# Moving the next input's normalisation forward and turning the probabilities by DMA in a two-layer graph kernel

## The chip, the core and the metric

The kernel runs on one core of a Trainium2 chip. The core has a matrix engine (TensorE, PE in the profile), a vector engine (DVE), a scalar engine (ACT), a general engine (GpSimd, POOL) and a queue that issues the transfers (SyncE, SP). Each of them works through its own instructions in the order in which they are written, and semaphores tie them together. The metric is the device time of one execution in microseconds (us); lower is better.

## The reference

The input `x` is 128 graphs of 64 nodes with 384 features each, and `adj` is a 64 x 64 adjacency for each graph. Cut to what matters:

```python
h = relu(layernorm(x))                                  # norm 0
q, k, v = (h @ W + b for W, b in ((Wq, bq), (Wk, bk), (Wv, bv)))      # 12 heads of 32
scores = q @ k.T / sqrt(32) + beta * adj ; scores[adj <= 0] = -9e15    # per head and graph
x = x + softmax(scores) @ v
h = relu(layernorm(x))                                  # norm 1
for r in range(2):                                      # rounds "E" and "F"
    a = softmax(h @ h.T / sqrt(384)) * adj ; attn = a / (sum(a) + 1e-10)
    ctx = (attn * upper) @ (h @ Wl.T + bl) + diag(attn) * (h @ Ws.T + bs) + (attn * lower) @ (h @ Wr.T + br)
    h = relu(layernorm(ctx) * g + beta)
x = x + h
```

Float32 accuracy is kept by splitting every matmul operand into a 16-bit high half and a 16-bit low half: each product is three matmuls (low x high, high x low, high x high).

## The kernel before, in words

One unit is four graphs, 256 node rows, held as T = 2 tiles of 128 partitions with two graphs each. There are U = 32 units. The kernel is software pipelined: one pass `body(i)` works on the attention of unit `u0 = i`, on round E of unit `uE = i - 1`, on round F of unit `uF = i - 2`, and on the output of unit `i - 3`. Passes -1 to 2 and 30 to 34 are written out; passes 3 to 29 are a hardware loop. Within a pass each engine has one fixed order of steps, and this order is what the change edits.

TensorE's order in a pass: the query and key projections QK (L388), the transposes TE of the new hidden state (L380), the value projection V (L398), the transposes TF, the round E weights of tile 0 DE (L426, L398), the scores S (L477), the similarities U (L413), the round F weights of both tiles DF (L426, L398), the transposes P of the probabilities (`flip_probabilities`, L488: 12 transposes), the transposes A of the joint attention (`flip_attention`, L443), the round E weights of tile 1 DE, the product of probabilities and values O (`attend`, L499: 72 matmuls of 128 x 128 weights by 33 columns), and the contexts CF and CE (L458). The eight banks of PSUM are handed out in turn by the list `FILLS`; `wait_bank` makes TensorE wait until the last reader of a bank's former content is done.

The probabilities before: DVE scales and masks the scores (L1001) and takes the row maxima (L1007), POOL subtracts them (`subtract_max`, L828), ACT takes the exponential in float32 in place in `s` (`exp_scores`, L657), TensorE turns them into PSUM, ACT copies each half of each bank as the high half into `px_hi` (L729, 8 copies), and DVE subtracts it to make the low half `px_lo` (L1084, 8 subtractions). `px` holds for each head a block-diagonal 128 x 128 matrix of two graphs, whose off-diagonal part is zeroed once at the start.

The chain of the next input, called norm 0: DVE takes the statistics of `x_ln` (`norm_stats("0", i + 1)`), POOL makes the inverse root (`inverse_root("0", i + 1)`, L780 to L791), ACT writes the normalised high half and the full value (`norm_split(i + 1)`, L593 and L596, two of each), POOL subtracts to make the low half (`h_nat`, L873, twice), and SP issues one DMA transpose into `hT_A` (L362), which the next pass's QK reads. In the kernel before, these steps stand late in each engine's order: the statistics behind the second tile of the scores, the inverse root behind `weigh_adjacency` (`ea`, L801), the split behind the exponentials, the low half behind the addition to `x_res` (L864), and the DMA transpose last but one in SP's order.

SP's order in a pass: four copies of the query and key halves into `qx` (L321), the store of the output (L331), `x_old` from `x_mid` (L336), `x_mid` from `x_res` (L341), the load of `x_res` (L345, which waits for the landing of the `x_mid` copy), the load of `adjs` (L350), two loads of `adj0` (L288), the DMA transpose (L362), and the load of `x_ln` two units ahead (L366).

One more tie matters. `d_full` has two slots that rounds E and F share, so DVE's `weigh_full` of round E, tile 1, waits until POOL's `weigh_lo("F", uF, 0)` has read the slot.

Of the kernel before, what the change touches and what calls it, by code (L numbers as in the profile page):

```python
# [57 lines left out]
def wround(r, which):  # L58
# [11 lines left out]
    + [("P", k) for k in range(4)] + 2 * [None] + [("A", 0)] + [("DE", k) for k in range(3, 6)]  # L70
# [7 lines left out]
LAG = {"QK": 0, "V": 0, "S": 0, "P": 0, "O": 0,  # L78
# [4 lines left out]
def banks():  # L83

    return {fill: n % 8 for n, fill in enumerate(FILLS) if fill}
# [9 lines left out]
    "qx_moved": 16 * HC, "x1_aged": 16, "x1_moved": 16, "stored": 16, "hA_turned": 16,  # L95
# [3 lines left out]
    "attn": 1, "a_hi": 1, "exp0": 2, "p_hi": 8,  # L99
# [3 lines left out]
    "s_t": 1, "madd": 1, "s_sum": 4, "s_max": 2, "p_lo": 8, "osum": 2, "o_ready": 2,  # L103
# [7 lines left out]
    "xb": 1, "s_sub": 2, "x1": 2,  # L111
# [3 lines left out]
def build(nc, x, adj, weights, cols, rows, biases, beta, out):  # L115
    U = x.shape[0] // UG
    ctx = ExitStack()
    with ctx:
# [35 lines left out]
        px = [sb(f"px_{n}", [P, T, H, G, N], F16) for n in ("hi", "lo")]  # L154
# [35 lines left out]
        def chunks_of(*bufs):  # L190
            return [b[:, k * D:(k + 1) * D] for b in bufs for k in range(b.shape[1] // D)]
        early = chunks_of(px[0][:, :, :, :, :].rearrange("p t h g q -> p (t h g q)").bitcast(F32)[:, 0:C * D],
                          px[1][:, :, :, :, :].rearrange("p t h g q -> p (t h g q)").bitcast(F32)[:, 0:C * D],
# [59 lines left out]
        def last_read(g, k):  # L253
# [3 lines left out]
                "P": ("p_lo", 2 * k + 2), "O": ("o_ready", k + 1), "TF": ("tF_hi", 2 + k),  # L257
# [23 lines left out]
        def _(sp):  # L281
# [29 lines left out]
            def body(i):  # L311
# [22 lines left out]
                if live(u - 1):  # L334
                    sp.wait_ge(sem["x1_aged"], due("x1_aged", u - 1))
                    sp.dma_start(x1_old[:, :, :], x1_mid[:, :, :]).then_inc(sem["x1_moved"], 16)  # L336
                if live(u):
# [18 lines left out]
                if live(i + 1):  # L356
                    if live(i):
                        sp.wait_ge(filled["V"], nth("V", i, 1))
                    sp.wait_ge(sem["hA_hi"], due("hA_hi", i + 1))
                    sp.wait_ge(sem["hA_lo"], due("hA_lo", i + 1))  # L360
                    sp.nop(nofuse=True)
                    sp.dma_start_transpose(hT["A"][:, :, :, :].rearrange("p c x (t n) -> p (c x t) n", t=T),  # L362
                                           h_nat[:, :, :, :, :].rearrange("p c x t d -> p (c x t d)"))\
                      .then_inc(sem["hA_turned"], 16)
                if live(i + 2):
                    sp.dma_start(x_ln[:, :, :], x_rows(i + 2)).then_inc(sem["x_in"], 16)  # L366
# [6 lines left out]
        def _(pe):  # L373
# [108 lines left out]
            def flip_probabilities(i, u):  # L482
                for t in range(T):
                    pe.wait_ge(sem["exp0"], due("exp0", u, t + 1))
                    for b in range(2):
                        wait_bank(pe, i, "P", 2 * t + b)
                        for pp in range(BP):
                            last = nc.tensor.transpose(ps("P", 2 * t + b)[:, pp * P:(pp + 1) * P],  # L488
                                                       s[:, t, BP * b + pp, :], ident[:, :])
                        last.then_inc(filled["P"], 1)  # L490

            def attend(i, u):
                pe.wait_ge(sem["v_lo"], due("v_lo", u))
                for t in range(T):
# [73 lines left out]
        def _(act):  # L568
# [99 lines left out]
            def body(i):  # L668
# [36 lines left out]
                if live(uE):  # L705
                    weigh_hi("E", uE, 0)
                if joint_live(v):
# [7 lines left out]
                if live(i + 1):  # L715
                    norm_split(i + 1)
                if is_first(i + 1):
                    split_weights(range(2, 3))
# [4 lines left out]
                if live(u0):  # L723
                    for n in range(2 * T):
                        act.wait_ge(filled["P"], nth("P", u0, n))
                        t, b = n // 2, n % 2
                        for g in range(G):
                            own = slice(g * N, (g + 1) * N)
# [410 lines left out]
```

## Time and profile before

| what | value |
|---|---|
| median of 3 runs | 1366.35 us (1365.18 to 1367.51) |
| the profiled execution | 1365.38 us, its span 1363.7 us |
| TensorE busy | 1234.1 us, 91% of the span |
| VectorE busy | 1082.5 us, 79% |
| ScalarE busy | 803.2 us, 59% |
| GpSimd busy | 910.5 us, 67% |
| granted TensorE clock | 0.98 of full speed over the span |

The span is the profiled stretch from the first to the last instruction; the execution's own time is 1.7 us longer. Busy time is the union of an engine's instructions. In the rows further down, the first number of a timeline row is its start in microseconds from the span's start, the second its length, and a bracket at its end tells how long the engine sat idle before it and who ended that.

### The profile page before, as it was taken

The numbers are of one execution on the slowest core, as the hardware profiler recorded it, in microseconds if no ns is written. First come the engines' busy times: TensorE is split into PE (matmuls) and PEld (weight loads), VectorE is DVE, ScalarE is ACT, GpSimd is POOL, SyncE is SP. The second block draws the span as 40 slices with busy tenths as digits, with TensorE's granted clock in tenths as the row PEclk, the third lists the DMA queues.
The fourth block names the chain that finished last, engine by engine and source line by source line (L and its number), as shares of the span: only waits on it lengthen the run. The fifth ranks groups of instructions, "written<-read, shape, count | busy, mean of one in ns | idle before, by whom it ended". The sixth has DMA issues, their size and how long they took to land.

```text
span 1363.7 us, 45173 instructions
## 1 busy us (share of the span) xinstructions
PE 1234.1 (91%) x16640; PEld 898.5 (66%) x16640; DVE 1082.5 (79%) x2372; ACT 803.2 (59%) x1854; POOL 910.5 (67%) x1145
## 2 busy tenths in 40 slices
PE   2679999999999999999999999999999999999974
PEld 2456677766677666666776766777676676666652
DVE  3767888888888888888888888888888888888854
ACT  4545655665665665566566556656656655665542
POOL 3556767667776676777766767677677766767654
PEclk9789999999999999999999999999999999999987
DMA  7412232222323222222322232322223232232210
GB/s 198 110 49 78 68 89 71 65 76 77 88 65 88 69 54 83 83 78 76 88 58 65 77 88 66 88 76 67 69 77 88 65 88 69 54 88 68 63 38 35
DMA packets 225142, 103.71 MB, mean 76 GB/s; under 512 B 188240, under 2 KB 216784, under 8 KB 225104
## 3 DMA queue, kind: packets, MB, share of 16 engines
q1 hardware_dynamic: 225104, 103.19, 27.8%
q8 instruction: 25, 0.41, 0.1%
q14 instruction: 13, 0.11, 0.0%
HBM read 40.25 MB, written 12.58 MB: 39 GB/s over the span
## 4 chain that ended last, share of the span: by engine, by line
PE 46%; POOL 19%; issue 19%; DVE 7%; ACT 2%; POOLq 1%; DVEq 0%
PE bank L388 13%; PE bank L398 11%; PE bank L426 9%; PE bank L477 4%; POOL ea L801 4%; POOL x_res L864 4%; POOL d_half_E L821 4%; POOL h_nat L873 3%; PE bank L380 3%; PE bank L413 3%; POOL d_half_F L821 3%; DVE s L1001 2%; DVE stats L915 2%; PE bank L458 2%; DVE mv L919 1%
## 5 line engine op out<-in xcount | busy, mean ns | idle before, releaser
L426 PE MATMUL bank<-w_hi,hT_E 128*64 128x384 f16 x1536 | 208.0, 333 | 19.2 <-DVE px_lo L1084 18.9
L1084 DVE TENSOR_TENSOR px_lo<-bank,px_hi 64x384 f16<-64x384 f32 x256 | 142.2, 555 | 102.9 <-ACT px_hi L729 95.8
L426 PE MATMUL bank<-w_hi,hT_F 128*64 128x384 f16 x1536 | 199.8, 328 | 0.0
L388 PE MATMUL bank<-hT_A,w_hi 128*128 128x256 f16 x1152 | 192.9, 275 | 0.0
L388 PE MATMUL bank<-hT_A,w_lo 128*128 128x256 f16 x576 | 158.5, 275 | 24.9 <-DMA hT_A<-h_nat 24.8
L821 POOL TENSOR_TENSOR d_half_E<-d_full,d_half_E 128x384 f16<-128x384 f32 x128 | 114.6, 916 | 88.7 <-ACT d_half_E L614 88.7
L821 POOL TENSOR_TENSOR d_half_F<-d_full,d_half_F 128x384 f16<-128x384 f32 x128 | 114.5, 915 | 82.8 <-ACT d_half_F L614 82.8
L828 POOL TENSOR_TENSOR s<-s,s_max 128x768 f32<-128x768 f32 x64 | 94.2, 1472 | 79.1 <-DVE s_max L1007 79.1
L984 DVE TENSOR_TENSOR d_full<-bank,bias_rows 128x384 f32<-128x384 f32 x256 | 130.5, 547 | 14.9 <-PE bank L426 14.7
L426 PEld LDWEIGHTS bank<-w_hi,hT_E 128*64 128x64 f16 x1536 | 92.7, 111 | 71.4 <-issue 40.5
L839 POOL TENSOR_TENSOR hT_F<-hT_full,hT_F 128x256 f16<-128x256 f32 x96 | 76.6, 807 | 83.7 <-ACT hT_F L698 83.0
L426 PE MATMUL bank<-w_lo,hT_E 128*64 128x384 f16 x768 | 130.6, 331 | 0.0
L426 PE MATMUL bank<-w_lo,hT_F 128*64 128x384 f16 x768 | 127.1, 327 | 0.0
L665 ACT ACTIVATE q_both<-bank,param_cols 128x256 f16<-128x256 f32 x96 | 41.3, 464 | 144.6 <-PE bank L388 144.6
L729 ACT CAST px_hi<-bank 64x384 f16<-64x384 f32 x256 | 120.8, 472 | 5.4
L388 PEld LDWEIGHTS bank<-hT_A,w_hi 128*128 128x128 f16 x1152 | 113.6, 99 | 13.7
L426 PEld LDWEIGHTS bank<-w_hi,hT_F 128*64 128x64 f16 x1536 | 87.7, 110 | 45.1 <-issue 10.1
L614 ACT CAST d_half_E<-d_full 128x384 f16<-128x384 f32 x128 | 62.5, 512 | 85.7 <-DVE d_full L984 85.5
L398 PE MATMUL bank<-w_hi,hT_E 128*128 128x384 f16 x384 | 104.7, 328 | 0.0
L398 PE MATMUL bank<-w_hi,hT_F 128*128 128x384 f16 x384 | 104.7, 328 | 0.0
L398 PE MATMUL bank<-w_hi,hT_A 128*128 128x384 f16 x384 | 98.8, 326 | 0.0
L388 PEld LDWEIGHTS bank<-hT_A,w_lo 128*128 128x128 f16 x576 | 56.8, 99 | 40.8 <-issue 34.2
(138 smaller groups left out, 3585.0 us busy)
## 6 DMA issues: line engine op xcount, KB each, us to landing
x_ln<-x SPq DMA_DIRECT2D x32, 384.0 KB, 3.4
x_res<-x SPq DMA_DIRECT2D x32, 384.0 KB, 3.2
qx_both<-q_both SPq DMA_DIRECT2D x128, 96.0 KB, 2.3
x_mid<-x_res SPq DMA_DIRECT2D x32, 384.0 KB, 2.7
x_old<-x_mid SPq DMA_DIRECT2D x32, 384.0 KB, 2.9
out<-c_F SPq DMA_DIRECT2D x32, 384.0 KB, 2.6
adj<-adj SPq DMA_DIRECT2D x64, 64.0 KB, 2.7
adjs<-adj SPq DMA_DIRECT2D x31, 128.0 KB, 3.1
```

Of the source, the lines that this page charges most:

```text
L388: last = nc.tensor.matmul(out_ap, wh[:, w, c, m * P:(m + 1) * P], h_[:, c, hh, node0:node0 + nodes], start=(n == 0), stop=(n == 3 * C - 1))
L398: last = nc.tensor.matmul(out_ap, h_[:, c, hh, t * P:(t + 1) * P], wh[:, w, c, :], start=(n == 0), stop=(n == 3 * C - 1))
L426: last = nc.tensor.matmul(out[side * N:(side + 1) * N, 0:D], h_[:, c, hh, at], wh[:, wround(r, which), c, :], start=(n == 0), stop=(n == 3 ...
L477: last = nc.tensor.matmul(dst, qx[qh][:, c * UG + graph, slot:slot + 2, :].rearrange("p h q -> p (h q)"), k_half[kh][:, c, graph * N:(grap ...
L614: nc.scalar.copy(d_half[stage_][:, t, gr, 0, :], d_full[:, of, gr, :])\
L729: nc.scalar.copy(px[0][own, t, 2 * BP * b:2 * BP * (b + 1), g, :], ps("P", n)[own, 0:BP * P].rearrange("p (h q) -> p h q", q=N))\
L801: nc.gpsimd.tensor_tensor(ea[:, span, :, :], am[:, span, :, :], u_s[:, span, :].unsqueeze(2).to_broadcast([P, span.stop - span.start, 3, N ...
L821: nc.gpsimd.tensor_tensor(d_half[stage_][:, t, gr, 1, :], d_full[:, of, gr, :], d_half[stage_][:, t, gr, 0, :], ALU.subtract)\
L828: nc.gpsimd.tensor_tensor(rows_of, rows_of, s_max[:, t, :].unsqueeze(2).to_broadcast([P, PAIRS * G, N]), ALU.subtract).then_inc(sem["s_sub ...
L839: nc.gpsimd.tensor_tensor(hT["F"][:, c, 1, :], hT_full[:, c, :], hT["F"][:, c, 0, :], ALU.subtract).then_inc(sem["tF_lo"], 1)
L984: nc.vector.tensor_tensor(dst, ps(g, 3 * t + which)[:, 0:D], bias_rows[:, r, which // 2, :], ALU.add)\
L1084: nc.vector.tensor_tensor(px[1][at], ps("P", n)[own, 0:BP * P].rearrange("p (h q) -> p h q", q=N), px[0][at], ALU.subtract).then_inc(sem[" ...
```

## The change

Four things change together. First, the steps of norm 0 for unit i + 1 are written earlier on DVE (behind the low half of TE), POOL (behind `side_adjacency`; its low half behind `weigh_lo("E", uE, 0)` and ahead of `subtract_max`), ACT (ahead of `similarity_exp`) and SP (ahead of the copy to `x_mid`, with the load of `x_ln`). Second, the probabilities are no longer turned by TensorE: ACT writes the exponential twice, once in 16 bits as the high half and once in float32; POOL subtracts to make the low half right behind `weigh_adjacency`; SP issues one DMA transpose per tile, last in its order. Third, `attend` waits for both DMA transposes and runs 144 matmuls with 64 x 64 weights, one per graph, in place of 72 with 128 x 128; neighbouring matmuls lie in opposite quarters of the array and in different banks. Fourth, TensorE's order is now DF, DE of tile 1, A, O; the list of banks is shorter, and on ACT and DVE the work on DE of tile 1 stands ahead of that on A.

The core of the diff:

```diff
-    + [("P", k) for k in range(4)] + 2 * [None] + [("A", 0)] + [("DE", k) for k in range(3, 6)]
+    + [("DE", k) for k in range(3, 6)] + [("A", 0)]
+    out["CE", 1] = out["A", 0]
-        px = [sb(f"px_{n}", [P, T, H, G, N], F16) for n in ("hi", "lo")]
+        p_nat = sb("p_nat", [P, T, 2, PAIRS, P], F16)
+        pT = sb("pT", [P, T, 2, PAIRS, P], F16)
@@ SP, body: moved up, between the copies to x_old and to x_mid
+                if live(i + 1):
+                    if live(i):
+                        sp.wait_ge(filled["V"], nth("V", i, 1))
+                    sp.wait_ge(sem["hA_hi"], due("hA_hi", i + 1))
+                    sp.wait_ge(sem["hA_lo"], due("hA_lo", i + 1))
+                    sp.dma_start_transpose(hT["A"]..., h_nat...).then_inc(sem["hA_turned"], 16)
+                if live(i + 2):
+                    sp.dma_start(x_ln[:, :, :], x_rows(i + 2)).then_inc(sem["x_in"], 16)
@@ SP, body: new, last, in the place of the above
+                if live(i):
+                    if live(i - 1):
+                        sp.wait_ge(filled["O"], nth("O", i - 1, 1))
+                    for t in range(T):
+                        sp.wait_ge(sem["p_hi"], due("p_hi", i, t + 1))
+                        sp.wait_ge(sem["p_lo"], due("p_lo", i, t + 1))
+                        sp.dma_start_transpose(pT[:, t, :, :, :].rearrange("p x a k -> p (x a) k"),
+                                               p_nat[:, t, :, :, :].rearrange("p x a k -> p (x a k)"))\
+                          .then_inc(sem["p_turned"], 16)
@@ TensorE: flip_probabilities is removed
             def attend(i, u):
                 pe.wait_ge(sem["v_lo"], due("v_lo", u))
-                for t in range(T):
-                    wait_bank(pe, i, "O", t)
-                    pe.wait_ge(sem["p_lo"], due("p_lo", u, 4 * (t + 1)))
+                wait_bank(pe, i, "O", 0)
+                wait_bank(pe, i, "O", 1)
+                pe.wait_ge(sem["p_turned"], due("p_turned", u))
+                for first in range(2):
                     for h in range(H):
                         for n, (ph, vh) in enumerate(((1, 0), (0, 1), (0, 0))):
-                            last = nc.tensor.matmul(ps("O", t)[:, h * VC:(h + 1) * VC],
-                                                    px[ph][:, t, h, :, :].rearrange("p g q -> p (g q)"),
-                                                    v_half[vh][:, t, h, :], start=(n == 0), stop=(n == 2))
-                    last.then_inc(filled["O"], 1)
+                            for g in range(G):
+                                t = (first + g) % 2
+                                own = slice(g * N, (g + 1) * N)
+                                last = nc.tensor.matmul(ps("O", t)[own, h * VC:(h + 1) * VC],
+                                                        pT[own, t, ph, h // 2, (h % 2) * N:(h % 2 + 1) * N],
+                                                        v_half[vh][own, t, h, :], start=(n == 0), stop=(n == 2))
+                                if (first, h, n) == (1, H - 1, 2):
+                                    last.then_inc(filled["O"], 1)
@@ TensorE, body
-                if live(u0):
-                    flip_probabilities(i, u0)
+                if live(uE):
+                    weigh(i, "DE", "E", 0, 1)
                 if joint_live(v):
                     flip_attention(i, v)
-                if live(uE):
-                    weigh(i, "DE", "E", 0, 1)
@@ ACT
             def exp_scores(u, t):
                 act.wait_ge(sem["s_sub"], due("s_sub", u, t + 1))
+                if live(u - 1):
+                    act.wait_ge(sem["p_turned"], due("p_turned", u - 1, 16 * (t + 1)))
+                nc.scalar.activation(p_nat[:, t, 0, :, :], s[:, t, :, :], ACT.Exp).then_inc(sem["p_hi"], 1)
                 nc.scalar.activation(s[:, t, :, :], s[:, t, :, :], ACT.Exp).then_inc(sem["exp0"], 1)
@@ ACT, body: norm_split(i + 1) moves ahead of similarity_exp; the 8 copies of L729 go;
@@ weigh_hi("E", uE, 1) moves ahead of attention_hi
@@ POOL: new, behind weigh_adjacency and ahead of weigh_lo("F", uF, 0)
+            def probabilities_lo(u, t):
+                pool.wait_ge(sem["p_hi"], due("p_hi", u, t + 1))
+                pool.wait_ge(sem["exp0"], due("exp0", u, t + 1))
+                if live(u - 1):
+                    pool.wait_ge(sem["p_turned"], due("p_turned", u - 1, 16 * (t + 1)))
+                nc.gpsimd.tensor_tensor(p_nat[:, t, 1, :, :], s[:, t, :, :], p_nat[:, t, 0, :, :], ALU.subtract)\
+                    .then_inc(sem["p_lo"], 1)
@@ POOL, body: inverse_root("0", i + 1) moves behind side_adjacency; the low half of h_nat moves behind
@@ weigh_lo("E", uE, 0); the addition of param_rows to x_res moves behind weigh_lo("E", uE, 1);
@@ the two memsets of px in zero_fill go
@@ DVE, body: norm_stats("0", i + 1) moves behind relu_lo("TE", ...); the 8 subtractions of L1084 go;
@@ weigh_full("DE", "E", 0, uE, 1) moves ahead of attention_lo; both tiles of O wait for O's last matmul
```

## Rows read from the trace of the kernel before

**Rows 1.** The chain that ended last, by time: start, us, what.
```profile
134.51 6.00 PE bank L388 x54
...
1256.53 6.00 PE bank L388 x54
```

**Rows 2.** Busy time per engine in one pass of the loop.
```profile
695.60:735.67 40.07, 38.14 (x521) 27.83 (x522) 33.26 (x74) 24.63 (x57) 28.09 (x36) 1.00 0.28 75
```

**Rows 3.** Waits of TensorE in that pass: us in total, times, longest.
```profile
PE bank L443 <- ACT attn L640: 0.8, 1, 0.8
...
PE bank L426 <- DVE px_lo L1084: 0.7, 1, 0.7
...
PE bank L458 <- POOL d_half_E L821: 0.5, 1, 0.5
```

**Rows 4.** Timeline of TensorE from DF's end to CF.
```profile
722.76 1.47 PE L488 MATMUL bank<-ident,s 128*128 128x128 f32 x12
725.01 0.63 PE L443 MATMUL bank<-ident,attn 128*128 128x128 f32 x4 [0.78 <-ACT attn L640]
...
727.87 0.35 PE L426 MATMUL bank<-w_hi,hT_E 128*64 128x384 f16 x2 [0.65 <-DVE px_lo L1084]
...
730.93 0.18 PE L499 MATMUL bank<-v_hi,px_lo 128*128 128x33 f16 x1
...
732.83 1.17 PE L458 MATMUL bank<-d_half_F,aT 128*64 128x384 f16 x12
```

**Rows 5.** Timeline of TensorE, the similarities of 64-column weights.
```profile
712.48 0.76 PE L413 MATMUL bank<-hT_E 128*64 128x64 f16 x36
713.07 0.74 PE L413 MATMUL bank<-hT_F 128*64 128x64 f16 x36
```

**Rows 6.** Timeline of DVE, where the statistics will follow.
```profile
703.89 1.01 DVE L926 SCALAR_TENSOR_TENSOR hT_E<-bank,hT_E 128x512 f16<-128x512 f32 x2
...
716.11 1.01 DVE L915 BATCH_NORM_STATS2 stats<-x_ln 128x6 f32<-128x384 f32 x2
717.22 0.25 DVE L919 BATCH_NORM_AGGREGATE mv<-stats 128x2 f32<-128x6 f32 x2
```

**Rows 7.** Timeline of POOL in the same pass.
```profile
706.75 2.50 POOL L839 TENSOR_TENSOR hT_F<-hT_full,hT_F 128x256 f16<-128x256 f32 x3 [2.50 <-ACT hT_F L698]
709.37 1.82 POOL L844 TENSOR_TENSOR c_F<-c_F,x_old 128x768 f32<-128x768 f32 x1
711.14 1.79 POOL L821 TENSOR_TENSOR d_half_E<-d_full,d_half_E 128x384 f16<-128x384 f32 x2
713.16 1.47 POOL L828 TENSOR_TENSOR s<-s,s_max 128x768 f32<-128x768 f32 x1 [0.23 <-DVE s_max L1007]
...
717.70 1.82 POOL L801 TENSOR_TENSOR ea<-am,u_s 128x768 f32<-128x768 f32 x1
719.61 0.22 POOL L780 TENSOR_SCALAR ve<-mv 128x2 f32<-128x2 f32 x1
...
721.03 1.79 POOL L821 TENSOR_TENSOR d_half_F<-d_full,d_half_F 128x384 f16<-128x384 f32 x2
```

**Rows 8.** Timeline of ACT in the same pass.
```profile
714.31 0.21 ACT L621 ACTIVATE u_nmax<-u_max 128x4 f32<-128x4 f32 x1 [3.88 <-DVE u_max L935]
...
717.78 0.84 ACT L657 ACTIVATE s<-s 128x768 f32<-128x768 f32 x1 [1.21 <-POOL s L828]
...
721.19 0.71 ACT L593 ACTIVATE h_nat<-x_ln,shift,rstd 128x384 f16<-128x384 f32 x1 [1.75 <-POOL shift L791]
```

**Rows 9.** Timeline of SP in the same pass (issue times).
```profile
715.01 0.52 SPq L341 DMA_DIRECT2D x_mid<-x_res  x1
717.86 0.39 SPq L345 DMA_DIRECT2D x_res<-x  x1
...
719.08 1.50 SPq L288 DMA_DIRECT2D adj<-adj  x2
730.70 1.46 SPq L362 DMA_TRANSPOSE hT_A<-h_nat  x1
732.38 0.41 SPq L366 DMA_DIRECT2D x_ln<-x  x1
```

**Rows 10.** The DMA transpose of `h_nat`, whole span, 32 times.
```profile
DMA to landing us min/median/max: 3.2/3.3/6.5
```

More of the change, by code:

```diff
@@ L83, in banks @@
 def banks():
-    return {fill: n % 8 for n, fill in enumerate(FILLS) if fill}
+    out = {fill: n % 8 for n, fill in enumerate(FILLS)}
+    out["CE", 1] = out["A", 0]
+    return out
 BANK_OF = banks()
@@ L706, in body @@
                     weigh_hi("E", uE, 0)
+                if live(i + 1):
+                    norm_split(i + 1)
+                if is_first(i + 1):
+                    split_weights(range(2, 3))
                 if joint_live(v):
@@ L722, in body @@
                     weigh_hi("F", uF, 1)
[L723 to L728, printed above, removed]
-                            nc.scalar.copy(px[0][own, t, 2 * BP * b:2 * BP * (b + 1), g, :],
-                                           ps("P", n)[own, 0:BP * P].rearrange("p (h q) -> p h q", q=N))\
-                                .then_inc(sem["p_hi"], 1)
                 if is_first(i + 1):
@@ L769, in zero_fill @@
                 for half in range(2):
-                    nc.gpsimd.memset(qx[half].rearrange("p a b c -> p (a b c)").bitcast(F32), 0.0)
-                for half in range(2):
-                    last = nc.gpsimd.memset(px[half][:, :, :, :, :].rearrange("p t h g q -> p (t h g q)").bitcast(F32),
-                                            0.0)
+                    last = nc.gpsimd.memset(qx[half].rearrange("p a b c -> p (a b c)").bitcast(F32), 0.0)
                 last.then_inc(zeroed, 1)
@@ L879, in body @@
                     zero_fill()
+                if live(u0):
+                    subtract_max(u0, 0)
+                    subtract_max(u0, 1)
+                if joint_live(v):
+                    weigh_adjacency(v)
+                if live(u0):
+                    probabilities_lo(u0, 0)
+                    probabilities_lo(u0, 1)
+                if live(uF):
+                    weigh_lo("F", uF, 0)
+                    weigh_lo("F", uF, 1)
                 if live(uE):
                     weigh_lo("E", uE, 1)
+                if live(u0):
+                    pool.wait_ge(sem["xres_in"], due("xres_in", u0))
+                    nc.gpsimd.tensor_tensor(x_res[:, :, :], x_res[:, :, :],
+                                            param_rows[:, 0:1, :].to_broadcast([P, T, D]), ALU.add)\
+                        .then_inc(sem["xb"], 1)
                 if live(u0):
@@ L997, in score_sums @@
             def score_sums(u, t):
+                if live(u - 1):
+                    dve.wait_ge(sem["p_lo"], due("p_lo", u - 1, t + 1))
                 for b in range(2):
@@ L1028, in body @@
                     relu_lo("TE", "E", uE, "tE_hi", "tE_lo")
+                if live(i + 1):
+                    norm_stats("0", i + 1, x_ln, "x_in")
+                    if is_first(i + 1):
+                        split_weights(range(6))
+                        dve.wait_ge(const_in, 48)
+                        dve.wait_ge(cols_scaled, 1)
                 if live(uO):
@@ L1062, in body @@
                     score_sums(u0, 1)
-                if live(i + 1):
-                    norm_stats("0", i + 1, x_ln, "x_in")
-                    if is_first(i + 1):
-                        split_weights(range(6))
-                        dve.wait_ge(const_in, 48)
-                        dve.wait_ge(cols_scaled, 1)
                 if is_first(u0):
@@ L1076, in body @@
                     weigh_full("DF", "F", 1, uF, 1)
[L1077 to L1085 removed]
+                if live(uE):
+                    weigh_full("DE", "E", 0, uE, 1)
                 if joint_live(v):
                     attention_lo(v)
[L1088 to L1089 removed]
                 if live(u0):
```

81 lines of the change are left out of this document (20 added, 61 removed).

## The prediction

> **What bounds the kernel now.** I read the page's shares first, then the chain of waits for the period, then the waits of one pass, and last the timelines of every engine through that pass. TensorE is busy most of the time, so the first question is how much of a pass it merely waits. The chain shows the same QK group once per pass: from 134.51 to 1256.53 there are 28 passes of 40.07 us [rows 1]. In the pass that begins at 695.60, TensorE is busy 38.14 of 40.07 us, and the other engines have 7 to 15 us to spare [rows 2]. Its 1.93 us of idle time are three waits: 0.78 in front of A for the attention that ACT scales, 0.65 in the middle of DE of tile 1 for a bank that the low half of the probabilities still holds, 0.50 in front of the last context for the low half of d [rows 3, 4]. So the kernel is bound by TensorE's own work, with a tail of short waits in the last third of the pass. A change pays only by taking work from TensorE or by removing these three waits, and it costs whatever new wait TensorE meets.
>
> All times below without a trace position are microseconds after the start of QK in a pass: 722.76 is 27.16.
>
> **TensorE's own part.** P goes. Between the start of P (722.76) and the start of A (725.01) lie 2.25 us, the 12 transposes and the wait for `attn` [rows 4]. DE of tile 1 now follows DF at 27.16 and takes its 4.7 us without the 0.65 wait, because the bank that waited for the low half no longer exists in the list. A comes after it, at 31.9, by which time ACT's `attn` is ready: it depends on `ea` of POOL, which I find below at 24.7, four short DVE steps and 1.3 us of ACT, so near 28. Covered by 3 us or more. The 0.50 wait in front of CE goes as well: POOL's `weigh_lo` of tile 1 needs DE's result, which now comes about 3 us earlier, and I find it done near 34, with CE's second tile due at 36. So 3.40 us leave the pass. O then starts at 730.93 - 2.25 - 0.65 = 728.03, which is 32.43.
>
> O grows. Before, its 72 matmuls take 1.9 us (730.93 to 732.83, a change of array shape included), 25.6 ns apart [rows 4]. After, there are 144 with weights a quarter as large and the same 33 columns. The trace has no 64 x 64 weights. Its nearest rows are the similarities: 64 columns of weights, neighbours in opposite halves of the array, 36 in 0.59 us, 16.4 ns each [rows 5]. At that rate 144 take 2.36 us, 0.5 more than before. The lower bound is pairs that run wholly beside each other, 72 x 25.6 ns = 1.84 (nothing more); the upper is no overlap at all, 144 x 25.6 ns = 3.69 (1.85 more). I take 0.5, since the similarities are the same pattern of alternating quarters, and 0.1 for one more change of array shape. TensorE's pass without new waits: 40.07 - 3.40 + 0.6 = 37.3 us.
>
> The 33-column matmuls of before start 25.6 ns apart [rows 4]. The Trainium skill (TensorEngine Tiling (Array Packing), Instruction Overhead) says a matmul has about 60 cycles of overhead, so that one with a single column takes as long as one with 60; the trace agrees, as 60 cycles at 2.4 GHz are 25 ns. By that rule alone, halving the weights' rows saves nothing per instruction and only the overlap of neighbours counts: 1.84 us if they overlap, 3.69 if they don't, which are the two bounds above.
>
> **The moved chain on DVE, POOL and ACT.** What feeds the probabilities must now be followed, because O waits for the last DMA transpose and everything of POOL's and SP's order in front of it counts. DVE's relu_lo ends at 704.90, 9.3; the statistics and aggregates behind it take 1.35 [rows 6], so POOL's inverse root starts at 10.7. POOL waits for it in place of starting the low half of TF (11.15 before). The root takes 1.42 (719.61 to 721.03), then TF's low half 2.50, the output's addition 1.77, `weigh_lo` of E 1.79 [rows 7]: 18.2. The low half of `h_nat` is new here, the same size as `weigh_lo`, 1.8: 20.0. `subtract_max`, which began at 17.56 before, comes after it: 2 x 1.47, to 22.9; `ea` 1.82, to 24.7; the two low halves of the probabilities. No row has that shape with two inputs of 768 columns and 16-bit output; `weigh_lo` is half of it at 0.9, so 1.8 each; the bounds are 1.47 (the subtraction with a broadcast) and 2.0. They end at 26.5 and 28.3. Everything behind them on POOL shifts: `weigh_lo` of F to 31.9, of E to 33.7, the bias onto `x_res` to 35.5, all ahead of their readers (CF at 34.9, CE at 36, the addition of o at 35.6). DVE's d_full of DE tile 1 waits for the first of `weigh_lo` F, done at 29.2, half a microsecond behind TensorE's fill: covered. POOL's busy time grows to 31.7 of 37.7 us.
>
> ACT's split moves into its 3.88 us of waiting for `u_max`; DVE's 1.35 in front of `weigh_hi` of E leave 2.5 of it, which four instructions of 0.6 to 0.7 just fill [rows 8]. The second exponential costs 0.75 per tile; the four of them run from 21.5 to 24.5, ahead of POOL's need at 24.7. ACT loses eight copies, DVE eight subtractions; neither was the bound, so their 4 us each earn nothing by themselves.
>
> **SP's queue.** This is where I expect the last wait. The DMA transpose of `h_nat` waits for its low half at 20.0 and takes 1.68 until the load of `x_ln` is issued; the copy to `x_mid`, which before waited for nothing of this, is issued at 22.3; `x_res` follows its landing, 2.85 later, at 25.1; `adjs` and `adj0` take 1.22 and 1.50, to 27.85 [rows 9]. Only now the first probability transpose is issued, at 28.0 although its data are ready at 26.5, and the second at 29.55, 1.5 us behind. Each is of the same size as that of `h_nat` (1536 columns of 16 bits), whose landing takes 3.3 [rows 10]. Both have landed at 32.85; O was due at 32.43. So TensorE waits 0.4 us: period 37.7. Bounds: if the queue runs 0.5 earlier there is no wait (37.3); a landing of 6.5, the longest of the rows, gives 36.05 and a wait of 3.6.
>
> **The sum.** 40.07 - 37.7 = 2.37 us per pass, over the 30 passes 2 to 31 that carry all stages: 71 us. Passes 0 and 1 have fewer stages and are held up by weights; the tail has no probabilities, and there A no longer has DE behind it to hide ACT's and DVE's copies, 1 to 1.5 us once. I count plus and minus 3 for these, net nothing. The profiled execution of 1365.4 becomes 1294; the median lies 1.0 above that execution, within the spread, so 1294 stands for both.
>
> **The other half of the loop.** O's result goes through DVE, POOL, DVE, POOL and ACT to z1, which TE needs 5.84 us into the next pass. From O's end that is 0.7 us closer than before, but nothing of DVE stands in the way any more (its DE work is done before O), so I find z1 ready near 4.3. QK's third bank now waits for the second CE to be read, at about 3, due at 4. Both covered by 1 us or more.
>
> **Rivals.**
> A. The forecast: TensorE-bound, a wait of 0 to 1 us at O. 1278 to 1312. Chance 0.52.
> B. The 64 x 64 matmuls don't run beside each other: 3.69 in place of 2.36 adds 1.33 x 30 = 40 us: 1334. For it: weights of this shape appear nowhere in the trace, and each pair shares the instruction stream. Against: the similarities show 16.4 ns with neighbours in different column halves [rows 5]. 0.14.
> C. The probabilities come 1 to 2.5 us later than I find, by POOL or by SP's queue, but still gain: 1312 to 1360. For it: POOL has no wait left between 10.7 and 35, so each delay adds up. 0.20. Here the waits in front of O would be 1.4 to 2.9.
> D. Slower. A DMA transpose that runs among ordinary loads takes as long as the first one of the kernel did, 6.5 us, because the weights were being loaded then [rows 10]. In the kernel before every later one ran with nothing else in flight: the last issue in front of it is 10 us earlier [rows 9]. Now `x_res`, `adjs` and `adj0` are just ahead. The second would land at 29.55 + 6.5 = 36.05, a wait of 3.6, period 40.9, 0.85 more than before: 30 passes make 25 us, 1391. It decides against the change from a landing at 35.2, 5.65 us after the issue (32.43 plus the 2.77 that TensorE gains). For it: all three go through one queue. Against: at the start some 5 MB of weights were in flight, here under 1 MB. 0.12.
> Some 0.02 is left for a difference that can't be told, which several small misses together would give.
>
> As to D, the rows show 3.3 us for 393 KB alone. The Trainium skill (DMA: Bandwidth & Descriptors, Anatomy of one DMA) gives some 2 us of fixed completion time and the rest by size, for another issuing path; by that the loads ahead would delay a transpose by their bytes alone, under 1 us, which speaks for A against D. No run here shows it yet.
>
> **Chances.** Faster by over 0.2% (what a measurement of this kernel can tell from no change) in A, B and C: 0.86; within 0.2%: 0.02; slower, D: 0.12. Range for 8 in 10: from 1272 (no wait gives 1282, and O at its lower bound would give 15 less, so two thirds of that) to 1346, which takes in B and two thirds of C. A's own range is 1278 to 1312.
>
> **What would show it.** Period 37.7 between QK starts; TensorE busy 37.2 in a pass, its one wait in front of O, 0.4, ended by the DMA into `pT`. O's 144 matmuls in 2.4 us. No wait at A, DE or CE. SP issues the second probability transpose at 29.5, right behind the first and not straight behind POOL's low half; landing 3.3 for each. POOL's low halves 1.8 each, ending at 28.3. The forecast is wrong if O takes more than 3, if a landing is over 4.5, or if POOL or DVE, not SP, releases the last step before O by more than 1 us.

## The result, and the profile after

The changed kernel takes 1443.88 us (median of 4 runs, 1435.32 to 1446.49) against 1366.17 before: 1.056 times as long, 95% interval 1.051 to 1.061. I had forecast 1294. The profiled execution took 1446.49 us, with a span of 1444.2.

The page of the kernel after: the busy shares, then the granted clock in 40 slices (9 is 90% or more, 8 and below are stretches with a lowered clock inside), then two groups (line, engine, operation, count, busy time, mean ns, idle time in front and who ended it), then two lines of the list of transfers with the median us from issue to landing (the second stands only in the full list, not on the page).

```profile
PE 1273.6 (88%) x18560; PEld 918.8 (64%) x18560; DVE 969.5 (67%) x2116; ACT 736.2 (51%) x1662; POOL 1025.3 (71%) x1207
...
PEclk9679989999999999999999999999999999999986
...
L512 PE MATMUL bank<-v_hi,pT 64*64 64x33 f16 x3072 | 108.9, 200 | 112.2 <-DMA pT<-p_nat 112.2
...
x_mid<-x_res SPq DMA_DIRECT2D x32, 384.0 KB, 4.2
...
pT<-p_nat SPq DMA_TRANSPOSE x64, 4.0
```

One group of TensorE now carries 112 us of idle time, in front of O. The waits in front of A, inside DE and in front of CE are gone, as forecast. The timeline of TensorE tells how the 112 us are spread: the starts of O in passes 0, 1, 2, 16 and 31, with the wait in front of each in brackets.

```profile
58.47 0.24 PE L512 MATMUL bank<-v_hi,pT 64*64 64x33 f16 x2 [20.37 <-DMA pT<-p_nat]
100.94 0.23 PE L512 MATMUL bank<-v_hi,pT 64*64 64x33 f16 x2 [8.73 <-DMA pT<-p_nat]
142.35 0.20 PE L512 MATMUL bank<-v_hi,pT 64*64 64x33 f16 x2 [1.67 <-DMA pT<-p_nat]
...
736.47 0.20 PE L512 MATMUL bank<-v_hi,pT 64*64 64x33 f16 x2 [2.92 <-DMA pT<-p_nat]
...
1368.24 0.20 PE L512 MATMUL bank<-v_hi,pT 64*64 64x33 f16 x2 [0.28 <-DMA pT<-p_nat]
```

From pass 2 to pass 31 lie 29 passes of 42.27 us. In the kernel before, O of pass 2 starts at 129.76 and O of pass 31 at 1290.05, 40.01 apart on average. So of the 80.5 us between the two spans, 12.6 are lost before O of pass 2, 65.6 in the 29 passes, and 2.3 behind O of pass 31. I had put the first at 0, plus or minus 3, and the second at 69 us of gain.

The pass in which O starts at 736.47 begins its QK at 701.11, so O starts at 35.4 where it was due at 32.4. Busy time by stretch of that pass, as in [rows 2] (the columns are length, then PE, PEld, DVE, ACT and POOL busy with their counts, the granted clock, DMA share, GB/s): from QK's start to the end of the wait, from O's start to QK's, and the start of the next QK.

```profile
701.10:736.40 35.30, 32.45 (x414) 23.21 (x412) 26.65 (x59) 22.59 (x51) 29.91 (x36) 1.00 0.44 108
736.40:743.60 7.20, 7.13 (x168) 5.16 (x168) 3.63 (x10) 0.00 (x0) 1.96 (x2) 0.59 0.00 0
743.60:750.00 6.40, 6.40 (x57) 5.60 (x56) 5.22 (x16) 2.81 (x6) 4.98 (x11) 0.93 0.00 0
```

The reader is to see the third number from the right. Up to O the clock is 1.00, that is 2.4 GHz. Behind the wait it is 0.59, mostly at the lower level of 1.2 GHz, and still 0.93 at the start of QK. O, CF and CE take 7.1 us, from 736.47 to the next QK at 743.61; at full clock they take 4.5 (in e1_loads_last below, from 706.32 to 710.79). In the kernel before, no stretch from 90 us to 1297 us has a lowered clock. So the loss has two parts: the wait, and what the wait does to the matmuls behind it.

SP's issues in that pass explain the wait (start, length of the issue):

```profile
721.30 1.45 SPq L348 DMA_TRANSPOSE hT_A<-h_nat  x1
722.97 0.40 SPq L352 DMA_DIRECT2D x_ln<-x  x1
723.51 0.53 SPq L357 DMA_DIRECT2D x_mid<-x_res  x1
727.83 0.38 SPq L361 DMA_DIRECT2D x_res<-x  x1
728.41 0.37 SPq L366 DMA_DIRECT2D adjs<-adj  x1
728.98 1.49 SPq L293 DMA_DIRECT2D adj<-adj  x2
730.71 3.34 SPq L380 DMA_TRANSPOSE pT<-p_nat  x2
```

and POOL's in the same pass, that it is SP and not POOL:

```profile
711.33 0.44 POOL L783 TENSOR_SCALAR ve<-mv 128x2 f32<-128x2 f32 x1 [2.63 <-DVE mv L933]
...
712.26 1.25 POOL L789 TENSOR_TENSOR rstd<-ve,half_power 128x2 f32<-128x2 f32 x1
...
719.43 1.80 POOL L871 TENSOR_TENSOR h_nat<-x_ln,h_nat 128x384 f16<-128x384 f32 x2
...
725.82 3.26 POOL L839 TENSOR_TENSOR p_nat<-s,p_nat 128x768 f16<-128x768 f32 x2
```

POOL ends the second low half at 729.08, 28.0 after QK's start; SP issues the first transpose at 730.71 and the second 1.7 later. For 4.32 us, from 723.51 to 727.83, SP has stood waiting for the copy to `x_mid` to land; in [rows 9] the same step took 2.85.

### The profile page after: what moved, and what is told of

Same layout as the page of the kernel before. It is cut to its first block and busy times, and to the rows that moved or that the text cites. A ratio compares the mean times of both kernels' runs of the same rounds, so it can differ in the third digit from the quotient of the medians.

```text
span 1444.2 us, 48664 instructions
## 1 busy us (share of the span) xinstructions
PE 1273.6 (88%) x18560; PEld 918.8 (64%) x18560; DVE 969.5 (67%) x2116; ACT 736.2 (51%) x1662; POOL 1025.3 (71%) x1207
## 5 line engine op out<-in xcount | busy, mean ns | idle before, releaser
L512 PE MATMUL bank<-v_hi,pT 64*64 64x33 f16 x3072 | 108.9, 200 | 112.2 <-DMA pT<-p_nat 112.2
L442 PE MATMUL bank<-w_hi,hT_E 128*64 128x384 f16 x1536 | 202.3, 332 | 4.1 <-DVE s L1017 4.1
L404 PE MATMUL bank<-hT_A,w_hi 128*128 128x256 f16 x1152 | 198.5, 280 | 0.0
L512 PEld LDWEIGHTS bank<-v_hi,pT 64*64 64x64 f16 x3072 | 106.4, 135 | 118.7 <-issue 118.7
L900 POOL TENSOR_TENSOR x_res<-hT_full,x_res 128x384 f32<-128x384 f32 x64 | 62.6, 999 | 149.8 <-DVE hT_full L1105 149.8
L998 DVE TENSOR_TENSOR d_full<-bank,bias_rows 128x384 f32<-128x384 f32 x256 | 135.3, 548 | 45.2 <-PE bank L442 40.1
L783 POOL TENSOR_SCALAR ve<-mv 128x2 f32<-128x2 f32 x64 | 20.5, 320 | 155.2 <-DVE mv L933 155.2
L1103 DVE RECIPROCAL o_rsum<-bank 128x12 f32<-128x12 f32 x64 | 14.5, 227 | 172.5 <-PE bank L512 172.5
L512 PE MATMUL bank<-v_lo,pT 64*64 64x33 f16 x1536 | 106.2, 199 | 0.0
L839 POOL TENSOR_TENSOR p_nat<-s,p_nat 128x768 f16<-128x768 f32 x64 | 104.0, 1648 | 0.3 <-ACT s L672 0.3
```

What stands on the lines that cost most here:

```text
L404: last = nc.tensor.matmul(out_ap, wh[:, w, c, m * P:(m + 1) * P], h_[:, c, hh, node0:node0 + nodes], start=(n == 0), stop=(n == 3 * C - 1))
L442: last = nc.tensor.matmul(out[side * N:(side + 1) * N, 0:D], h_[:, c, hh, at], wh[:, wround(r, which), c, :], start=(n == 0), stop=(n == 3 ...
L512: last = nc.tensor.matmul(ps("O", t)[own, h * VC:(h + 1) * VC], pT[own, t, ph, h // 2, (h % 2) * N:(h % 2 + 1) * N], v_half[vh][own, t, h, ...
L783: nc.gpsimd.tensor_scalar(ve[which][:, :], mv[which][:, :, 1], LN_EPS["01EF".index(which)], None, ALU.add)\
L839: nc.gpsimd.tensor_tensor(p_nat[:, t, 1, :, :], s[:, t, :, :], p_nat[:, t, 0, :, :], ALU.subtract)\
L900: nc.gpsimd.tensor_tensor(x_res[:, t, :], o[:, t, :], x_res[:, t, :], ALU.add)\
```

## The experiments

T is the theory at this point: SP's order makes the second transpose 2.9 us late, and the idle time of that length on TensorE halves the clock behind it. R1: POOL's chain is late by itself. R2: the 64 x 64 matmuls lower the clock by themselves.

**e1_loads_last.** SP's order alone:

```diff
@@ SP, body
-                if live(i + 2):
-                    sp.dma_start(x_ln[:, :, :], x_rows(i + 2)).then_inc(sem["x_in"], 16)
...
-                if live(i + 1) and live(i):
-                    sp.wait_ge(sem["madd"], due("madd", i))
-                    load_adj0(i + 1)
...
                           .then_inc(sem["p_turned"], 16)
+                if live(i + 1) and live(i):
+                    sp.wait_ge(sem["madd"], due("madd", i))
+                    load_adj0(i + 1)
+                if live(i + 2):
+                    sp.dma_start(x_ln[:, :, :], x_rows(i + 2)).then_inc(sem["x_in"], 16)
```

> The changed kernel, with the load of x_ln and the two loads of adj0 moved behind the two probability transposes in SP's order. Theory T (SP's order makes the transposes late, and the wait at O of about 2.9 us is what halves the clock afterwards): x_mid lands 2.85 after its issue again, the second transpose is issued right behind POOL's low half at about 28.4 after QK's start and lands near 32.2, the wait at O falls from 2.9 to under 0.4 us, the granted clock stays at full speed in the loop, O's 144 matmuls take 2.5 us, a pass takes 37.4 to 37.8 in place of 42.4 us: 1290 to 1305 us in all. Rival R1 (POOL's chain is late by itself): the wait stays over 2 us, over 1420. Rival R2 (the 64 x 64 matmuls halve the clock by themselves): no wait, but O takes 4 to 5 us and the clock still falls in every pass: 1350 to 1370.

Measured: 1318.12 us (1314.89 to 1320.97), 0.965 of the kernel before, interval 0.963 to 0.968. SP's issues in one pass of it:

```profile
732.58 1.45 SPq L348 DMA_TRANSPOSE hT_A<-h_nat  x1
734.17 0.54 SPq L355 DMA_DIRECT2D x_mid<-x_res  x1
737.13 0.40 SPq L359 DMA_DIRECT2D x_res<-x  x1
737.74 0.37 SPq L364 DMA_DIRECT2D adjs<-adj  x1
738.82 1.70 SPq L375 DMA_TRANSPOSE pT<-p_nat  x1
```

The copy's landing is back at 2.96 us, and the first transpose is issued 0.7 us after `adjs`, as soon as POOL's low half is there. Its TensorE starts of O, three in a row:

```profile
706.32 0.20 PE L512 MATMUL bank<-v_hi,pT 64*64 64x33 f16 x2 [0.48 <-DMA pT<-p_nat]
744.80 0.20 PE L512 MATMUL bank<-v_hi,pT 64*64 64x33 f16 x2 [1.02 <-DMA pT<-p_nat]
782.09 0.20 PE L512 MATMUL bank<-v_hi,pT 64*64 64x33 f16 x2 [0.39 <-DMA pT<-p_nat]
```

and one pass by busy time:

```profile
706.40:744.70 38.30, 37.15 (x580) 27.11 (x579) 29.97 (x67) 23.57 (x54) 33.58 (x41) 1.00 0.40 99
```

The wait is at most 1.2 us in place of 2.9, and 24 passes (O at 254.02 to O at 1160.33) take 37.76 each. The clock stays at 1.00 in all of them but one: behind the wait of 1.20 us in front of O at 858.34 it fell, for about 3.4 us.

```profile
858.40:864.40 6.00, 6.00 (x168) 4.34 (x169) 3.34 (x9) 0.00 (x0) 4.26 (x4) 0.72 0.25 76
```

R1 and R2 both fall: nothing of POOL or of the matmuls was changed. The total is 13 us above the top of what I expected. More than half of that is lost at the start: O of pass 0 is at 58.87, after a wait of 20.45, and O of pass 2 at 137.51, 7.8 us behind the kernel before (the changed kernel was 12.6 behind there). The order of three loads on an engine that computes nothing is worth 126 us between the changed kernel and this one.

**e2_x_ln_last and e3_adj0_last.** Each does one half of e1: e2 moves only the two lines of `x_ln`, e3 only the three of `load_adj0`.

> The changed kernel, with only the load of x_ln moved behind the probability transposes; adj0 stays ahead. T: the copy to x_mid is no longer behind the load of x_ln, so x_res comes 1.5 to 2 us earlier and so do the transposes: wait at O 0.9 to 1.4 us. With a wait of that size the clock may hold (0.78 did not lower it before): then 38.5 us per pass, 1325; if it falls, 1375. R1: no change, 1440.

> The changed kernel, with only the two loads of adj0 moved behind the probability transposes; the load of x_ln stays ahead. T: 1.7 us of issue leave the path, wait at O 1.2 us: 38.6 us per pass and 1330 if the clock holds, 1380 if it falls. R1: no change, 1440.

Measured: e2 1346.06 us (two runs, within 0.5 of it), e3 1386.78 (1382.4 to 1391.2). Both gain, as T has it. e2 lies between my two figures (1325 with the clock held, 1375 with it lowered): its waits are 0.9 to 1.9 us, and the clock falls behind some of them. e3 lies above both of mine (1330 and 1380): I had a wait of 1.2 us, and it is 1.5 to 2.8, since the two transposes, now directly behind two loads, take 3.7 to 4.9 us to issue in place of 3.3, and land after 4.4 at the median in place of 4.0. How much of each miss is the wait and how much the clock was not separated. The median landing of the copy to `x_mid` is 2.8 us in e2 and stays 4.2 in e3: it is the load of `x_ln`, issued just ahead, that delays it, as `adj0` is not in front of it. Three waits of e2, from TensorE's timeline:

```profile
606.55 0.20 PE L512 MATMUL bank<-v_hi,pT 64*64 64x33 f16 x2 [1.81 <-DMA pT<-p_nat]
646.13 0.20 PE L512 MATMUL bank<-v_hi,pT 64*64 64x33 f16 x2 [1.03 <-DMA pT<-p_nat]
684.61 0.20 PE L512 MATMUL bank<-v_hi,pT 64*64 64x33 f16 x2 [1.58 <-DMA pT<-p_nat]
```

and the four microseconds behind each, by busy time and clock:

```profile
606.60:610.60 4.00, 4.00 (x158) 3.31 (x160) 1.41 (x5) 0.00 (x0) 1.99 (x2) 0.83 0.18 65
646.20:650.20 4.00, 4.00 (x166) 3.48 (x168) 1.67 (x6) 0.00 (x0) 1.95 (x2) 1.00 0.22 83
684.70:688.70 4.00, 4.00 (x166) 3.48 (x167) 1.45 (x5) 0.00 (x0) 1.99 (x2) 1.00 0.17 62
```

After 1.81 us the clock fell, after 1.03 and 1.58 it didn't, and after 1.45 in the pass at 722.96 it did. So there is no sharp length. In e3 the clock stayed up behind a wait of 2.26 us (at 266.34) and fell behind one of 1.67 (at 1034.69). Passes take 38.9 us in e2 (O at 257.27 to O at 1189.58, 24 passes) and 40.5 in e3 (O at 224.11 to O at 1236.87, 25).

**e4_busy_wait.** Nothing is earlier; TensorE works where it idled:

```diff
+                for _ in range(18):
+                    nc.tensor.matmul(ps("O", 0)[:, 0:D], ident_h[:, :], w_hi[:, WV, 0, :], start=True, stop=True)
                 pe.wait_ge(sem["p_turned"], due("p_turned", u))
```

> The changed kernel, with 18 extra matmuls of 384 columns (2.9 us) written just ahead of the wait for the probability transposes; their result is overwritten by O. Nothing is earlier, but TensorE is busy where it was idle. T: the idle time at O is under 0.3 us, the clock stays at full speed, O takes 2.5 us: 40.2 us per pass, some 65 us less than the changed kernel, 1375 to 1385. R2 (the clock falls for another reason than the idle time): 1440 to 1450, clock 0.91 as before.

Measured: 1392.89 us (1392.4 to 1393.4), 51 us below the changed kernel. In one pass, from O to O, and behind O:

```profile
668.50:708.86 40.36, 39.82 (x598) 28.59 (x599) 29.18 (x65) 22.65 (x51) 31.84 (x37) 1.00 0.38 94
708.90:712.00 3.10, 3.10 (x154) 2.88 (x156) 0.53 (x2) 0.00 (x0) 0.00 (x0) 1.00 0.00 0
```

The transposes land as late as before, TensorE runs 18 useless matmuls in every pass, and the kernel is faster. That is the clock alone: a pass goes from 42.27 to 40.36. The total is above the 1375 to 1385 that I expected; the wait that is left is 0.2 to 0.9 us, not under 0.3, and in two passes of the loop the clock fell all the same, behind waits of 0.83 us (at 264.52) and 0.62:

```profile
1233.41 0.20 PE L514 MATMUL bank<-v_hi,pT 64*64 64x33 f16 x2 [0.62 <-DMA pT<-p_nat]
```

```profile
1233.50:1237.50 4.00, 4.00 (x158) 3.30 (x159) 1.44 (x5) 0.00 (x0) 0.54 (x1) 0.83 0.00 0
```

The Trainium skill (TensorE: Matmul & The Clock Gate, Why this matters for your kernels) advises against idle gaps between bursts of matmuls, because the clock drops to its lower level. These runs agree that it drops, but here it also dropped behind gaps shorter than those that the page warns of (1.81 us in e2), and there the measurement decides.

**e5_late_o.** The reverse: the kernel before, with one wait more.

```diff
                 pe.wait_ge(sem["v_lo"], due("v_lo", u))
+                if live(u + 1):
+                    pe.wait_ge(sem["hA_turned"], due("hA_turned", u + 1))
                 for t in range(T):
```

> The kernel before, with one wait more: attend also waits until the next input's DMA transpose has landed (about 38.4 after QK's start, O was due at 35.3). No DMA-turned probabilities and no 64 x 64 matmuls. T (idle time of TensorE of this length halves the clock behind it): TensorE idles some 3 us in front of O in every pass, and the clock falls to half for 3 to 7 us behind it; O, CF, CE and the start of QK take up to twice as long: 44.5 to 46.5 us per pass, 1495 to 1560 in all. R2 (it was the 64 x 64 matmuls): only the 3 us less the 0.5 wait at CE, 42.6 us per pass, 1440, with the clock at full speed.

Measured: 1480.36 us. One pass by busy time, O to O:

```profile
661.34:705.48 44.14, 39.65 (x521) 28.49 (x521) 33.36 (x73) 24.48 (x57) 27.84 (x36) 0.96 0.24 68
```

and the wait in front of its O, from the timeline:

```profile
705.48 0.18 PE L501 MATMUL bank<-v_hi,px_lo 128*128 128x33 f16 x1 [3.07 <-DMA hT_A<-h_nat]
```

A pass takes 44.26 us (QK at 622.68 to QK at 888.22, six of them). 40.07 + 3.1 - 0.5 (the wait at CE, now covered) is 42.7; the other 1.6 us are the lower clock, in a kernel with neither DMA-turned probabilities nor 64 x 64 matmuls. The run has a control of its own. In two passes of the loop the clock stayed up behind the same wait, and they are shorter by just that: from O at 530.95 to O at 573.59 are 42.64 us.

```profile
530.95 0.18 PE L501 MATMUL bank<-v_hi,px_lo 128*128 128x33 f16 x1 [3.06 <-DMA hT_A<-h_nat]
```

```profile
531.00:538.00 7.00, 7.00 (x125) 5.84 (x126) 5.70 (x14) 0.90 (x3) 3.91 (x7) 1.00 0.14 50
```

So a wait of 3 us makes the fall likely, not certain. The total lies below the range that I had written for T, since the clock was low for 3.4 us in nearly every pass and not for up to 7, and well above that of R2.

**e6_first_pass.** e1, and the norm of unit 1 at its old place in pass 0 alone:

```diff
@@ ACT
-                if live(i + 1):
+                if live(i + 1) and not is_first(i):
                     norm_split(i + 1)
...
                     weigh_hi("F", uF, 0)
+                if is_first(i):
+                    norm_split(i + 1)
```

and the same for the low half of `h_nat` on POOL (behind `probabilities_lo`) and its DMA transpose on SP (behind those of the probabilities).

> The changed kernel with the loads behind the probability transposes (as e1), and in pass 0 alone the normalisation of unit 1 at its old place on ACT, POOL and SP, behind the exponentials and the low halves of the probabilities. Theory: the 20 us in front of O in pass 0 come from ACT splitting weights until 44.3, then the norm, then POOL's low half, then the maxima; with the norm behind, the exponentials start at 44.3 and O some 6 us earlier. 1311 to 1314 us against 1318. Rival (the start is bound by the weights, so nothing comes of it, because pass 1 then waits for its input instead): 1318.

Measured: 1313.28 us (1310.28 to 1315.97), 0.962 of the kernel before (0.959 to 0.964). The wait at O of pass 0 falls from 20.45 to 15.79 us and O starts at 55.06. That is where I expected it (1311 to 1314), 4.8 us below e1 (the ranges of the runs just touch), and O is still 3.8 us earlier in pass 5 (250.26 against 254.02). No version is faster (e10, whose median is 0.1 us lower, can't be told from it): it is 130 us below the changed kernel and 52 below the kernel before.

**e7_norm_only.** The kernel before, and of the change only that norm 0 and its DMA transpose are written earlier on the four engines (the blocks of the change's diff, unchanged); TensorE still turns the probabilities.

> The kernel before, with only the first part of the change: norm 0 forward on DVE, ACT, POOL and SP; the probabilities are still turned by TensorE. Theory: the next input was never what TensorE waited for, its own work is unchanged, and the three waits of 1.9 us stay or grow a little because POOL's maxima come 2.4 us later: 40.0 to 40.8 us per pass, 1364 to 1388. Rival (the forward move costs or wins by itself): outside that.

Measured: 1348.42 us (1346.69 to 1348.84), 0.987 of the kernel before (0.986 to 0.989), 39.39 us per pass (QK at 609.09 to QK at 884.83, seven). A clear gain, where I expected none. ACT's timeline in one pass:

```profile
705.46 0.69 ACT L596 ACTIVATE x_ln<-x_ln,shift,rstd 128x384 f32<-128x384 f32 x1
715.25 1.28 ACT L640 ACTIVATE attn<-ea,rden 128x128 f32<-128x128 f32 x4 [2.14 <-issue]
```

and TensorE's:

```profile
715.09 1.47 PE L488 MATMUL bank<-ident,s 128*128 128x128 f32 x12
716.67 0.63 PE L443 MATMUL bank<-ident,attn 128*128 128x128 f32 x4
```

A follows P without the 0.78 us of [rows 4]. In the kernel before, ACT's four norm instructions, from 721.19 on [rows 8], stood directly in front of `attention_scale`, although DVE had finished its last input, `rden`, at 721.19; that is what A waited for. Two rows of the kernel before, of DVE and of ACT:

```profile
721.01 0.18 DVE L952 RECIPROCAL rden<-den 128x4 f32<-128x4 f32 x1
...
723.60 1.26 ACT L640 ACTIVATE attn<-ea,rden 128x128 f32<-128x128 f32 x4
```

I had looked at the norm's chain for its own reader and not at what it stood in front of.

**e8_dma_only.** The changed kernel with norm 0 back at its old places: the DMA-turned probabilities alone.

> The changed kernel, with norm 0 back at its old places on all engines and its DMA transpose behind those of the probabilities. Theory: the probabilities are no longer late (last landing near 31.5, O due at 32.4), but POOL, which now has the low halves of the probabilities too, makes the low half of h_nat near 36, and its DMA transpose lands near 39.5 after QK's start, 2 us after TensorE could begin the next QK: wait there of 2 us or more and a fall of the clock, 1370 to 1430. Rival (the late norm is still hidden): 1300 to 1320 and no wait at QK.

Measured: 1468.29 us, 1.075 of before. TensorE's waits in one pass (us in total, times, longest):

```profile
PE bank L474 <- POOL d_half_E L824: 2.9, 1, 2.9
PE bank L459 <- ACT attn L652: 0.7, 1, 0.7
PE bank L404 <- DMA hT_A<-h_nat: 0.3, 1, 0.3
```

O no longer waits. POOL is late elsewhere: the low half of d that the last context reads comes behind the low halves of both the probabilities and `h_nat`. I had the cause (POOL's 3.3 us more, late in the pass) and the wrong reader: CE first, QK only with what is left. A pass takes 43.3 us (A at 608.42 to A at 738.33, three), so the total is also above my 1430. The forward move of the norm is thus what DMA-turned probabilities need, and the two parts can't be priced apart: alone they are -17 and +103 us, together +78.

**e9_low_first.** e6, and on POOL the two `probabilities_lo` ahead of `weigh_adjacency`.

> As e6, and POOL makes the two low halves of the probabilities ahead of weigh_adjacency in place of behind it. Theory: in e6 the wait that is left at O (0 to 1.1 us, released by the DMA transpose) is POOL's; its low halves end 1.8 us earlier, so O's wait goes; the attention comes 1.8 us later than in e6, and A is due only at 31.9, so at most half a microsecond is lost there. 37.2 to 37.5 us per pass, 1298 to 1310 against 1313, and no pass with a lowered clock in the loop. Rival (A becomes the wait, since DVE's sums of the attention, written ahead of other work, wait for ea too): 37.8 us or more per pass, 1315 to 1335.

Measured: 1348.78 us (1347.2 to 1350.2), 35 us worse than e6. TensorE's waits in one pass:

```profile
PE bank L468 <- ACT attn L661: 1.0, 1, 1.0
PE bank L413 <- DVE c_E L1026: 0.5, 1, 0.5
```

The rival held in kind, but its size was short (1315 to 1335): A waits for the attention, and what DVE does behind its sums slips too, so that a QK bank is read late. A pass takes 39.2 us (A at 250.44 to A at 1190.47, 24). POOL's order in the change is right at this point.

**e10_split_late.** e6, and in pass 0 ACT's `split_weights(range(6, 9))` moved from ahead of the output's clip to behind the exponentials.

> As e6, and in pass 0 ACT splits the last three weights, which pass 2 needs, behind the exponentials. Theory: the 15.8 us in front of O in pass 0 are this splitting, which waits for the weights' landing; the exponentials then start near 40 in place of 45.7 and O is 5 to 6 us earlier: 1306 to 1309 against 1313. Rival (pass 1 takes it back, since the next norm is behind the splitting on ACT): 1313.

Measured: 1313.15 us (1309.56 to 1317.2), no different from e6. O of pass 0 starts at 50.87, 4.2 us earlier, but O of pass 1 is only 2.9 earlier (91.94 against 94.86) and O of pass 3 only 1.8 (169.05 against 170.84). That is the way of the rival, but inconclusive: the median shows nothing, and the runs scatter by nearly 8 us.

## Why the prediction was wrong, point by point

- **What bounds the kernel, and TensorE's own part: right.** In the changed kernel the end of A plus its seam puts O at 736.47 - 2.92 = 733.55, 32.44 after QK's start; I had 32.43. No wait is left at A, DE or CE. O's 144 matmuls at full clock take 2.48 us (pass 31, 1368.24 to 1370.72); I had 2.36. The pass without waits is 37.0: e4's 40.36 less its 18 extra matmuls (2.93 from their start to the end of their last step) and a wait of 0.4. I had 37.3.
- **The chain on DVE, POOL and ACT: right in sum.** POOL ends its last low half of the probabilities at 28.0; I had 28.3. That is luck in part, since its terms were off and cancelled: the inverse root took 2.68 us (711.33 to 714.01) and not 1.42, but the chain began 0.5 earlier, the low half of TF took 1.90 and not 2.50, and the two low halves of the probabilities 3.26 and not 3.6.
- **SP's queue: the first step that failed.** "The copy to `x_mid` ... is issued at 22.3; `x_res` follows its landing, 2.85 later." The issue was at 22.4, but the landing took 4.3, since the copy was now right behind the 384 KB of `x_ln` (e2 and e3 show that it is this load). The issues of the two probability transposes were 1.7 apart, not 1.5, and their landing 4.0, not 3.3. Together 1.45 + 0.2 + 0.7 on top of 0.4 give 2.8; measured 2.92. The landing came at 35.3. I had written that D decides from 35.2, so by my own sum the kernel would have been about as fast as before.
- **What the wait costs: the step that was missing.** I priced a wait at its own length. Over two microseconds per pass came on top, because the clock fell behind it. Work and wait make 37.1 + 2.9 = 40.0 us per pass, which is the kernel before; 42.27 were measured, and the difference of 2.3 us is 66 us in 29 passes, all of what the loop lost. e4 takes this part away and leaves the wait's length; e5 puts it into the kernel before. In the sum for D (1391 us) the same term was missing.
- **The start: mis-sized.** "Plus and minus 3" was 12.6 us: 4.6 at O of pass 0 (58.47 against 53.92), 4.9 more at O of pass 1 (100.94 against 91.45), 3.1 more at O of pass 2. In pass 0 ACT splits weights until 44.3. In the kernel before POOL's maxima don't depend on that and only the exponentials come behind it; in the changed one the norm, its low half on POOL, and behind it the maxima and the exponentials. The profile of before had the order of all of these; I didn't walk pass 0. In pass 1 it is SP's queue again, in part: with the loads moved (e1) the wait in front of O there is 5.36 us in place of 8.73. The rest of the start was not taken apart.
- **Rival B** (no overlap of the small matmuls) was wrong: 17 ns each. **Rival C** had the place and, at its upper end, the wait of 2.9, but with the wrong price (1360; by its own terms, 37.3 + 2.9 in each pass, it would be 1369). **Rival D** had the sign and the lane, but not the mechanism: no landing reached 6.5 (3.7 to 5.6).
- **The sentence on the fixed cost of a DMA**, by which the loads ahead would delay a transpose by less than 1 us, held for the transposes (0.7; which of the transfers beside them makes it was not found, as the median is 4.1 in e1 with `adj0` out of the way too). It was not applied to the copy in front of them, and there it did not hold: one load ahead cost 1.5 us.
- **The gain was there, two thirds of it.** With the loads behind the transposes it is 48 (e1) to 52 us (e6) of the 72 that I forecast. In e1's profile the 29 passes from O of pass 2 to O of pass 31 gain 59.4 us where I had 69, with waits of mostly 0.4 to 0.9 in place of 0.4 and a few passes at a lowered clock; the start takes back 7.8 and the stretch behind O of pass 31 2.3.

## What to carry to other kernels

When a transfer is moved ahead in a queue, follow the transfers behind it as carefully as the one that moves: a wait for a landing in the middle of an issuing queue hands its whole length to everything issued behind it, and loads that nobody needs in this pass belong behind the transfers that are waited for. Price a wait of TensorE that comes back in every pass at more than its length, because the clock may halve behind it (here it did, in some passes, behind waits down to about 1 us); a queue's order can be worth 9% of a kernel that computes the same things in the same order. Before calling a moved step free, ask not only who reads its result but what it stood in front of: here ACT's norm was the unseen cause of a wait.

## What the runs showed of the hardware

- In the changed kernel the idle gap in front of O, 2.65 to 3.37 us, came in every pass from 4 to 29 with a granted clock of 1.2 GHz for 3.4 to 6.8 us. In e5, gaps of 3.0 to 3.2 us were followed by such a fall in 26 of 29 passes, mostly for 3.4 us. Shorter gaps did it in some passes: behind 1.03, 1.11 and 1.14 us in e6 but not behind 1.07 and 1.18, behind 1.45 in e2 but not behind 1.58, and in e3 not even behind 2.26. The same gaps filled with 18 useless matmuls (3.09 us) kept 2.4 GHz in all but two passes of the loop. The falls cost 1.6 (e5) to 2.3 us (changed kernel) per pass.
- A 384 KB copy that lands after 2.7 us at the median in the kernel before took 4.2 when issued 0.54 us after a 384 KB load, and 2.8 again with that load moved (e2). A DMA transpose of 128 x 1536 16-bit elements landed in 3.3 at the median in the kernel before, with nothing just ahead, and in 4.0 among other transfers; directly behind two loads the issue itself took up to 3.1 us (e3; median 1.9, against 1.5 in the kernel before).
- 64 x 64 matmuls of 33 columns in alternate quarters of the array follow one another every 17 ns at full clock (2.48 us for 144), against 25.6 for one of 128 x 128.
- POOL's instructions on 128 x 2 elements took twice their time at the new place of the inverse root (0.44 against 0.22, 1.25 against 0.71), with DVE at work on `c_F` beside them. What in DVE's work does it was not tried.
